# Edge counts cleared by VectorE, and the switch router run tile by tile inside the last graph layer

## What was changed

Five edits. (1) The count matrix is cleared by VectorE and not by GpSimd. (2) GpSimd makes the ranges of the groups only once VectorE has made the first places (`step` 17). (3) Turned first weights go through four PSUM banks and not two. (4) Normalising, scoring, choosing, ranking and listing for the switch layer are done one tile at a time inside the loop of the last graph layer; self sums there use two banks and not four. (5) The first expert loads start after that loop; the bias of an expert is loaded by its own transfer of 256 KB, two experts ahead, from ScalarE's queue; the normalised rows are stored by tile and loaded back once for the output stage.

```diff
 first_layer, opening stage
-                    pool.memset(counts[:], 0.0).then_inc(added, 1)
                     pool.wait_ge(filled, 6)
                     pool.wait_ge(measured, 2)
+                    pool.wait_ge(step, 17)
                     pool.tensor_scalar(reached[:, 0, :], node_row[:], first_base[:, 0:1], ...)
...
                     dve.memset(nodes[:, NT - 1, :], 0.0).then_inc(measured, 1)
+                    dve.memset(counts[:], 0.0).then_inc(added, 1)
...
-                        if k >= 2:
-                            pe.wait_ge(cut_low, k - 1)
+                        if k >= 4:
+                            pe.wait_ge(cut_low, k - 3)
                         for o in range(KD):
-                            last = pe.transpose(ps_s[k % 2][...], natural[...], c["ident"][:])
+                            last = pe.transpose(ps_w[k % 4][...], natural[...], c["ident"][:])
 graph_layers, TensorE, in last_tile(t)
                     for j in range(NT):
                         pe.matmul(out, g.count[0:rows(j), j, cols(t)], zh[...], ...)
                         last = pe.matmul(out, g.count[0:rows(j), j, cols(t)], zl[...], ...)
+                        if t == 0 and j == 3:
+                            turn_router()
+                        if t >= 2 and j == 3:
+                            add_to_list(t - 2)       # 1 matmul
+                        if t >= 1 and j == 3:
+                            turn_x(t - 1)            # waits h_normed; 4 transposes
+                        if t >= 1 and j == 6:
+                            score(t - 1)             # waits x_taken; 4 matmuls of f32
                     last.then_inc(summed, 1)
+                    if t >= 1:
+                        rank(t - 1)                  # waits step 9(t-1)+6; 2 matmuls of f32
...
                 for t in range(NT):
                     last_tile(t)
+                add_to_list(NT - 2)
+                turn_x(NT - 1)
+                score(NT - 1)
+                rank(NT - 1)
+                add_to_list(NT - 1)
 graph_layers, VectorE
+                for t in range(1, NT):
+                    self_sum(t)
+                    choose_tile(t - 1)     # 7 small operations
+                    tile_sum(t)            # neighbour sum, bn_stats, bn_aggr
+                    place_tile(t - 1)      # 6 small operations
+                choose_tile(NT - 1)
+                place_tile(NT - 1)
+                dve.wait_ge(on_pe, 3 * NT + 1)
+                dve.tensor_copy(route.list_t[:], ps_list[:, P:P + E])
 graph_layers: GpSimd makes the two scales of each tile, ScalarE normalises it and copies
 the turned tile, SyncE stores its rows
 route_switch: one block is left
+            def _(sp):
+                loads.begin(sp)            # weights and biases of experts 0 and 1
 switch_experts, ScalarE
-                    store(2 * i, 0)
-                    store(2 * i + 1, 1)
+                    for u in range(2):
+                        store(2 * i + u, u)
+                        loads.load_bias(act, 2 * i + u + 2, u)
 switch_experts, SyncE, behind the last weight load
+                loads.load_h(sp)
```

More of the change, by code:

```diff
@@ L70, with __init__ @@
 class ExpertLoads:
-    def __init__(self, s, ex_w, ex_b):
-        self.ex_w, self.ex_b = ex_w, ex_b
+    def __init__(self, s, ex_w, ex_b, token_rows, h):
+        self.ex_w, self.ex_b, self.token_rows, self.h = ex_w, ex_b, token_rows, h
+        self.h_in = s.sem("h_loaded")
         self.w = [s.sbuf(f"w_{u}", [P, KD, D], F32) for u in range(2)]
-        self.bias = s.sbuf("bias", [P, E2, D], F32)
-        self.biases = s.sem("biases")
+        self.bias = [s.sbuf(f"bias_{u}", [P, D], F32) for u in range(2)]
+        self.biases = [s.sem(f"bias_loaded_{u}") for u in range(2)]
         self.loaded = [s.sem(f"loaded_{u}") for u in range(2)]
@@ L84, in begin, with load_bias, load_h @@
         self.load(sp, 1, 1)
-        sp.dma_start(self.bias[:], self.ex_b.rearrange("e d -> (e d)").partition_broadcast(P)).then_inc(self.biases, 16)
+        for u in range(2):
+            self.load_bias(sp, u, u)
+    def load_bias(self, eng, e, u):
+        eng.dma_start(self.bias[u][:], self.ex_b[bass.ds(e, 1), :].rearrange("e d -> (e d)").partition_broadcast(P)).then_inc(self.biases[u], 16)
+    def load_h(self, sp):
+        sp.dma_start(self.h[:], by_tile(self.token_rows)).then_inc(self.h_in, 16)
 class Stage:
@@ L452, in _ @@
                     for k in range(2 * KD):
-                        if k >= 2:
-                            pe.wait_ge(cut_low, k - 1)
+                        if k >= 4:
+                            pe.wait_ge(cut_low, k - 3)
                         for o in range(KD):
-                            last = pe.transpose(ps_s[k % 2][:, o * P:(o + 1) * P], natural[:, o, k * P:(k + 1) * P], c["ident"][:])
+                            last = pe.transpose(ps_w[k % 4][:, o * P:(o + 1) * P], natural[:, o, k * P:(k + 1) * P], c["ident"][:])
                         last.then_inc(on_pe, 1)
@@ L730, in dve_cut, with __init__, graph_layers @@
                           ALU.subtract).then_inc(self.cut_low, 1)
-def graph_layers(nc, c, normalize, g, nodes, count_rows, crowded, inverse):
+class SwitchRoute:
+    def __init__(self, s, sw_w, sw_b):
+        self.w, self.b = sw_w, sw_b
+        self.logits = s.sbuf("logits", [P, NT, E2], F32)
+        self.best = s.sbuf("best", [P, NT], F32)
+        self.chosen = s.sbuf("chosen", [P, NT], F32)
+        self.position = s.sbuf("position", [P, NT], F32)
+        self.list_t = s.sbuf("list", [P, E2], I32)
+def graph_layers(nc, c, normalize, g, nodes, count_rows, crowded, inverse, route, token_rows):
     L, C = g.L, len(CHUNKS)
@@ L759, in graph_layers, with view @@
         staged, used = s.sem("count_rest_staged"), s.sem("count_rest_used")
+        E = E2
+        room, views = [0], g.inverse_row
+        def view(n):
+            room[0] += n
+            return views[:, room[0] - n:room[0]]
+        column, lane_no, router_bias = view(E), view(P), view(E)
+        router_w = view(KD * E).rearrange("p (k e) -> p k e", e=E)
+        one, member, earlier, ranked = view(E), view(E), view(E), view(E)
+        kept_node, top = view(1), view(8)
+        where = s.sbuf("where", [P, 8], U32)
+        at_lane, node_of = rest[:, P:2 * P], rest[:, 2 * P:2 * P + E]
+        tile_t = [g.raw[:, u, :].rearrange("p (k n) -> p k n", k=KD) for u in range(2)]
+        router_rows = last_bias[0:E, :]
+        router_in, router_ready = s.sem("router_loaded"), s.sem("router_ready")
+        measured, scaled, h_normed = s.sem("x_measured"), s.sem("x_scaled"), s.sem("x_normed")
+        x_turned, x_taken = s.sem("x_turned"), s.sem("x_taken")
+        row_stored = [s.sem(f"token_row_stored_{u}") for u in range(2)]
+        on_pe, step, picked = s.sem("router_multiplied"), s.sem("route_step"), s.sem("node_picked")
+        ps_route = ps_s[2]
+        ps_list = ps_s[3]
         reloaded = s.sem("counts_reloaded")
@@ L781, in _ @@
                     g.load(sp, q)
+                sp.wait_ge(biased, NT)
+                sp.dma_start(router_rows, route.w).then_inc(router_in, 16)
+                sp.wait_ge(added, C * KD * (L - 1))
+                sp.dma_start(router_bias, route.b.partition_broadcast(P)).then_inc(router_in, 16)
+                for t in range(NT):
+                    sp.wait_ge(h_normed, t + 1)
+                    sp.dma_start(token_rows[t * P:(t + 1) * P, :], h[t % 2][:]).then_inc(row_stored[t % 2], 16)
+                for u in range(2):
+                    sp.wait_ge(row_stored[u], 16 * (NT // 2))
             @block.gpsimd
@@ L803, in _ @@
                             stage_rest(NT * m + j, j, *CHUNKS[i])
-                    for t in range(NT):
+                pool.wait_ge(added, C * KD * (L - 1))
+                pool.iota(column, pattern=[[1, E]], base=0, channel_multiplier=0, allow_small_or_imprecise_dtypes=True).then_inc(router_ready, 1)
+                pool.iota(lane_no, pattern=[[1, P]], base=0, channel_multiplier=0, allow_small_or_imprecise_dtypes=True).then_inc(router_ready, 1)
+                pool.memset(earlier, 0.0).then_inc(router_ready, 1)
+                for t in range(NT):
+                    with pool.If(has_rests(pool)):
                         for j in range(NT):
                             stage_rest(NT * (len(blocks) + t) + j, j, t * P, t * P + rows(t))
+                    scales(t)
             @block.scalar
@@ L840, in _ @@
                         cut_z(l + 1, t)
+                for t in range(NT + 1):
+                    if t >= 1:
+                        act.wait_ge(x_turned, t)
+                        if t >= 3:
+                            act.wait_ge(on_pe, 3 * (t - 3) + 2)
+                        act.copy(tile_t[(t - 1) % 2], ps_z[(t - 1) % 2][:].rearrange("p (k n) -> p k n", k=KD)).then_inc(x_taken, 1)
+                    if t < NT:
+                        act.wait_ge(scaled, 4 * t + 4)
+                        if t >= 2:
```

(118 more changed lines are left out.)

54 lines of the change are left out of this document (28 added, 26 removed).

## The program it belongs to

```python
x = x + _L0_gnn_ref(_layernorm(x), L0_gnn_w, edge_index)      # first layer
x = x + _L0_ffn_ref(_layernorm(x)[None], ...)[0]              # top-2 experts
x = x + _L1_gnn_ref(_layernorm(x), Ws_self, Ws_neigh, bs, src, dst)
x = x + _L1_ffn_ref(_layernorm(x)[None], switch_w, switch_b, expert_w, expert_b)[0]

def _L1_gnn_ref(...):                                         # L = 3
    for l in range(L):
        neigh = segment_sum(h[src], dst, n) * inv_deg
        h = h @ Ws_self[l] + neigh @ Ws_neigh[l] + bs[l]
        if l != L - 1: h = relu(h)

def _L1_ffn_ref(...):                                         # E = 16
    logits = xf @ switch_w.T + switch_b
    probs = softmax(logits); route_probs = max(probs); routes = argmax(probs)
    pos = rank of the token among those of its expert         # cumsum of the one-hots
    keep = pos < capacity
    y = einsum('ecd,efd->ecf', buf, expert_w) + expert_b[:, None, :]
    out = where(keep, y[routes, min(pos, capacity - 1)], xf) * route_probs
```

## Baseline

| | before |
|---|---|
| median of 3 runs (lowest, highest) | 1413.01 us (1412.68, 1420.34) |
| profiled execution | 1411.73 us, span 1410.0 us |
| PE, PEld busy | 1170.3 us (83%), 1009.1 us (72%) |
| DVE, ACT, POOL busy | 767.5, 594.7, 197.1 us |
| opening stage: last instruction starts | 51.89 us |
| from the last matmul of the graph layers to the first transpose of the experts | 1239.16 to 1292.74 us |
| one weight load of an expert, 1024 KB, issue to landing | 8.1 us (median of 16) |

### One profiled run, no edit

How to read it: one execution, slowest core, us unless ns; L and a number is a source line. 1 busy time by engine, 2 the same in 40 slices (tenths; PEclk the granted TensorE clock), 3 DMA queues, 4 the chain that set the end, 5 groups by cost and what they waited for, 6 DMA issues and landing times. The chain is left out here.

```text
span 1410.0 us, 19727 instructions
## 1 busy us (share of the span) xinstructions
PE 1170.3 (83%) x6027; PEld 1009.1 (72%) x6028; DVE 767.5 (54%) x1721; ACT 594.7 (42%) x1097; POOL 197.1 (14%) x264
## 2 busy tenths in 40 slices
PE   1688886727999999999999995089999999975992
PEld 0455575727988889898888884069989988874771
DVE  7799977663455674545345545622342332124665
ACT  0588801414666775665456664421121120031440
POOL 7000022611010110101010101503000000011213
PEclk9899998557999999999999997589999999965996
DMA  3400020235344663544244544500010100062885
GB/s 142 183 27 2 1 96 16 75 107 182 140 163 145 208 214 127 188 164 156 102 126 179 162 151 154 165 1 1 31 31 1 31 16 0 1 255 62 295 275 171
DMA packets 73797, 160.19 MB, mean 114 GB/s; under 512 B 4991, under 2 KB 5130, under 8 KB 73478
## 3 DMA queue, kind: packets, MB, share of 16 engines
q1 hardware_dynamic: 64870, 133.70, 26.8%
q0 software_dynamic: 6560, 21.50, 5.7%
q10 hardware_dynamic: 2304, 4.20, 0.8%
HBM read 128.33 MB, written 31.05 MB: 113 GB/s over the span
## 5 line engine op out<-in xcount | busy, mean ns | idle before, releaser
L1460 DVE TENSOR_TENSOR ffn_w_low<-ffn_w_raw,ffn_w_high 128x512 fp32r<-128x512 f32 x264 | 168.6, 688 | 70.0 <-ACT ffn_w_high L1455 70.0
L1455 ACT CAST ffn_w_high<-ffn_w_raw 128x512 fp32r<-128x512 f32 x264 | 150.7, 620 | 108.4 <-PE ffn_ps_y L1616 80.9
L1580 DVE TENSOR_TENSOR ffn_hidden_low<-ffn_hidden,ffn_hidden_high 128x512 fp32r<-128x512 f32 x128 | 88.7, 693 | 173.6 <-ACT ffn_hidden_high L1536 173.6
L1632 PE MATMUL ffn_ps_hidden<-ffn_x_high,ffn_w_high 128*128 128x352 f32 (+4 forms) x512 | 164.9, 322 | 12.0 <-issue 9.8
L1634 PE MATMUL ffn_ps_hidden<-ffn_x_high,ffn_w_low 128*128 128x352 f32 (+4 forms) x512 | 163.9, 320 | 0.0
L1633 PE MATMUL ffn_ps_hidden<-ffn_x_low,ffn_w_high 128*128 128x352 f32 (+4 forms) x512 | 163.9, 320 | 0.0
L1532 ACT ACTIVATE ffn_hidden<-ffn_ps_hidden,ffn_b_t 128x512 f32<-128x512 f32 x128 | 88.0, 688 | 77.7 <-PE ffn_ps_hidden L1634 76.5
L1616 PE MATMUL ffn_ps_y<-ffn_w_high,ffn_hidden_high 128*128 128x512 f32 x384 | 111.3, 398 | 0.0
L1616 PE MATMUL ffn_ps_y<-ffn_w_low,ffn_hidden_high 128*128 128x512 f32 x384 | 110.2, 395 | 0.0
L1616 PE MATMUL ffn_ps_y<-ffn_w_high,ffn_hidden_low 128*128 128x512 f32 x384 | 110.2, 395 | 0.0
L1632 PEld LDWEIGHTS ffn_ps_hidden<-ffn_x_high,ffn_w_high 128*128 128x128 f32 x512 | 97.6, 191 | 16.8 <-issue 11.2
(11 more groups left out here) (319 smaller groups left out, 2391.4 us busy)
## 6 DMA issues: line engine op xcount, KB each, us to landing
ffn_w_raw<-in_L_ffn_W SPq DMA_DIRECT2D x68, 1024.0 KB, 7.3
c_w<-in_L_ffn_expert_w SPq DMA_DIRECT2D x16, 1024.0 KB, 8.1
unit_rows<-ffn_y SPq DMA_DIRECT2D x8, 1024.0 KB, 4.8
unit_rows<-adjacency_zero_rows SPq DMA_DIRECT2D x28, 256.0 KB, 3.2
c_bias<-in_L_ffn_expert_b SPq DMA_DIRECT2D x1, 4096.0 KB, 18.6
expert_rows<-experts_y ACTq DMA_DIRECT2D x16, 256.0 KB, 5.1
count_rows<-counted_edge_counts SPq DMA_DIRECT2D x1, 3250.0 KB, 9.2
layer_w_raw<-in_L_gnn_Ws_neigh SPq DMA_DIRECT2D x12, 256.0 KB, 2.6
```

Of the source, the lines that this page charges most:

```text
L1455: act.copy(high[:, k, :], raw[u][:, k, :]).then_inc(w_high, 1)
L1460: dve.tensor_tensor(low[:, k, :], raw[u][:, k, :], high[:, k, :].bitcast(F32), ALU.subtract).then_inc(w_low, 1)
L1580: dve.tensor_tensor(hl[:, m, :], hid[:, m, :], hh[:, m, :].bitcast(F32), ALU.subtract).then_inc(h_low, 1)
L1632: pe.matmul(out, w1h[:, k, cols], xh[:, k, 0:width], start=(k == 0), stop=False)
```

## Timing with the edit

Change in run time: -1.4%.

| | before | after |
|---|---|---|
| median of 4 runs (lowest, highest) | 1413.63 us (1412.68, 1420.34) | 1395.68 us (1390.71, 1399.77) |
| ratio, 95% interval | | 0.9861 (0.9816 to 0.9907) |
| profiled execution's span | 1410.0 us | 1392.1 us |

What follows compares the result with a forecast made beforehand. The prediction took two stretches, opening and router, to be bounded by chains of small steps, not matmuls. Its sum: 1413 - 14 (opening) - 10 (router) + 4 (experts) = 1393 us, range 1379 to 1406.

Steps and rivals of the forecast that it cites:

- Opening stage: Start of the kernel, ending near 52 us: clearing on VectorE, ranges put off and four banks end it 14 us earlier.
- the places would be ready: Opening stage: with clearing on VectorE and the ranges put off, the places are ready some 13 us earlier.
- four banks: Opening stage: four PSUM banks take a few stalls out; no separate size given.
- The clearing on VectorE: Opening stage: clearing the counts takes VectorE an estimated 5 us, some of it before the edges land.
- Router: Last matmul to first expert transpose, 53.6 us: 20 us added inside the layer, 23 us left behind, 10 us saved.
- 1.8 us of work: Inside the last layer, at the higher clock: transposes, scores, ranks and list take an estimated 1.8 us per tile.
- 0.4 us of waiting for the choice: Inside the last layer: a 0.4 us wait for the choice, within the 20 us added.
- the last tile's own chain: Behind the last layer: the last tile's chain stays, 13 us of the 23 us left.
- the steps up to the issue of the gather: Behind the last tile: a block of small steps stays, 3 us of the 23 us left.
- The token gather: Before the experts: the gather stays, 6 us of the 23 us left, with the first weights landing about then.
- Expert loop: Experts: a 256 KB bias transfer per expert atop about 1.5 MB makes weights land later; 4 us lost.
- a way to a slower kernel: Layer stalls 18 us, transfer-bound experts 15 us, opening 5 us less: about 1427 us; chance of slower 0.05.

Runs made afterwards that it cites:

- The router's part alone: The kernel after with the three opening edits undone, against the kernel before: 1408.73 us for 1415.24, ratio 0.9955 (0.9933 to 0.9976).

## Review

### Why the prediction was right

The whole. The prediction named 1393 us, faster; measured were 1395.68 us for 1413.63 (ratio 0.9861, 0.9816 to 0.9907). The main cause of the gain is the opening stage: with its three edits alone the kernel took 1397.03 us for 1415.24 (0.9871), and the stage ended 15.5 us earlier. The router's part alone took 1408.73 us for 1415.24 (0.9955), a small gain that is the rest of two large amounts. That the total came so near is in part luck: the opening and the router gave together 3.4 us more than was put, the expert loop and a stretch that the sum did not hold took 5.5 us more.

Opening stage, said to end 14 us earlier: it ended 15.5 us earlier (51.9 to 36.4 us). The mechanism was the one named: work of GpSimd held VectorE. VectorE's first operation on the edge sources took 10.27 us while GpSimd cleared the counts and takes 0.36 us without it; three operations that took 2.07, 3.62 and 3.24 us beside GpSimd's ranges take 0.48, 0.42 and 0.69 us when the ranges come later. The Trainium skill states the rule behind both (SBUF — State Buffer, Who interferes with whom): VectorE in a mode that uses two ports, or with two inputs in SBUF against a GpSimd operation that reads it, shares a pair with GpSimd, and the later of the two blocks until the first is done. The traces agree: with only the clearing moved, each of the slow operations ended 0.3 to 0.5 us behind the GpSimd operation that had started just before it. By the same section a VectorE instruction with at most one input in SBUF, outside such a mode, is not held; the trace agrees, as the statistics took 6.03 us beside the ranges as without them.

The terms inside were less even. The prediction said that the places would be ready some 13 us earlier; they were 13.8 us earlier (the last operation of the places starts at 20.36 us, before at 34.14 us). It said that four banks would take "a few stalls out": with the other two edits in place they took 3.8 us off the stage, because the matmuls on the ranges stand behind the last transposes. Moving the clearing alone ended the stage 4.4 us earlier, putting off the ranges as well another 7.3 us. One cost was not foreseen: the matmul records on the ranges took 4.27 us, before 2.32 us, which is most of what keeps the clearing's own step at 4.4 us though VectorE had a head start of 6.4 us.

The clearing on VectorE was put at 5 us, an estimate that named no row. It took 5.47 us, starting 1.30 us after the operation in front of it. By the Trainium skill (VectorE: DVE Perf Modes, Zero memsets can be issued as uint32) a clearing to zero can be issued as 4-byte words, and a memset takes one cycle per element; with the 0.96 GHz of the same page that makes an estimate of 6.8 us for 6500 words; the trace agrees in the form, `128x6500 uint32`, and its 5.47 us with the 1.30 us in front, in which the row names nothing waited for, make 6.8 us.

Router, said to add 20 us inside the layer and to leave 23 us behind it: the layer grew by 18.7 us, 2.1 us for each tile, and 23.0 us were left (53.6 before), so 11.9 us were saved for 10. The prediction split this into 1.8 us of work and 0.4 us of waiting for the choice, that is for VectorE to pick each token's expert. TensorE's weight loads did wait 0.4 us for the choice in each of nine tiles, but they overlap with matmuls: the matmul behind that wait started only some 0.16 us later than the pace of the layer (0.39 us behind the one before it, where 0.23 is usual). So the sum of the two terms was near, with more work and less waiting in it than was put. The gain comes from two things at once: eight score matmuls take 0.96 us at a granted clock of 1.00 inside the layer where they took 1.73 us at 0.50 behind it (the prediction says 1.6 us, its row 1.73), and most of the stages with their barriers are gone from the way; no run separates the two. Of the 23.0 us that were left, the last tile's own chain took 12.5 us (put at 13) and the steps up to the issue of the gather 4.3 us (put at 3). The token gather, put at 6 us, took 6.3 us from issue to the first transpose, where it took 3.7 us before: the first weights are now issued only 4 us ahead of it, and the transfer engines are at a 0.80 share while it runs. That term had been put in the sum.

Expert loop, said to lose 4 us: it lost 6.8 us. This is the term that was mis-sized, and its mechanism, weights that land later, is right in part. With the 14 bias transfers of 256 KB left out of the loop it took 91.5 us where it took 97.0, so they cost 5.5 us (4.7 to 8.0 us by the spread over the eight profiled kernels); without the reload of the normalised rows as well, 90.8 us. Three kernels that load the biases in one transfer ahead of the loop, and the kernel before, had 90.2 to 92.3 us there. The weights did land later (8.9 us for 8.1, median), and TensorE's waits for them were 10.8 us, against 8.3 without the biases and 5.4 before. But that accounts for 2.5 of the 5.5 us. The prediction left out that ScalarE issues the biases in the same program order in which it cuts the tokens: in five of the sixteen experts the cut started some 0.4 us behind the issue of a bias and 2.3 to 2.7 us behind its transpose, where 0.7 us is usual. How the cost divides between the two stays open.

Between the opening and the last graph layer 2.7 us were lost that the sum did not hold, in code that the change does not touch. Over the eight profiled kernels this stretch lasted 1109.2 to 1116.3 us, so the traces cannot tell it from scatter; with the opening's edits alone it was 1113.3 us, the same as before.

The prediction also named a way to a slower kernel: TensorE standing still by 2 us in every tile, the experts bound by transfers and 15 us longer, and 5 us less from the opening. Its first part did not happen: in the whole layer TensorE's weight loads waited 3.9 us for the choice, 0.4 us in a tile, and never for the normalising. Of the 15 us in the experts 6.8 came, and the opening gave 1.5 us more than was put, not less.

### What to carry to other kernels

Work of GpSimd that runs beside VectorE is not free, even where nobody waits for its result: look for VectorE operations whose time is many times that of their like, and see which GpSimd operation ends with them. Hiding small TensorE work inside a stage that keeps the clock up costs its own time there, here 18.7 us, and pays for what it takes away behind, here 30.6 us; the difference is the gain, not the length of the stage removed. A load that is split and moved into a loop with transfers at a 0.8 to 0.9 share costs loop time even when no engine waits for it: here 5.5 us for 3.7 MB, a little under half of the 12 us that those bytes would take at the loop's 294 GB/s (an estimate). Look also at what the engine that issues such a load does next.

### What the runs showed of the hardware

The 20 matmul records on the ranges, one and the same code in all kernels, took 2.29 to 2.32 us in the two kernels in which GpSimd clears the counts, and 4.26 to 4.33 us in five of the six in which VectorE does; in the sixth, the one without loop biases, they took 2.29 us, and its opening ended at 34.5 and not 36.4 us. In the kernel after, the granted clock was 0.50 while they ran, and in that sixth kernel 1.00. But in the two kernels with two banks and VectorE's clearing the same 4.27 us stand under a granted clock of 1.00, so the clock's column does not settle it. The column itself is in doubt in the opening: eight transposes of 128 columns take 1.97 us there under a granted clock of 1.00 (the kernel before, from 41.83 us), which is the pace of four in 1.11 us at 0.50 in the tail after and not that of four in 0.64 us at 1.00 inside the layer. The slow form may thus be the lower clock where the column does not show it; that is not shown. Why it goes with the earlier start stays open; it is worth 2 us of this stage.

A 256 KB bias, the same 2 KB of one expert repeated to 128 partitions, took 7.5 us from issue to landing (median of 14) and cost the loop 0.39 us each (5.5 us by 14), though VectorE, its only reader, never waited for one in the list of waits. The price is paid by weights that land later and by cuts that stand behind the issue on ScalarE, in shares that no run separates.
